# Half of a graph kernel's block loads moved from SyncE's queue to GpSimd's

### What does this kernel compute?

```python
# x: (2048, 512) f32, adj: (2048, 2048) f32
def adjacent_mat(adj):
    adj = adj + jnp.eye(adj.shape[0], dtype=adj.dtype)
    deg = jnp.sum(adj, axis=1)
    dinv = jnp.where(deg > 0, deg ** (-0.5), 0.0).astype(adj.dtype)
    return dinv[:, None] * adj * dinv[None, :]
A_c = jax.lax.stop_gradient(A)                 # A = Coefficient2 = adj
adj = adjacent_mat((A_c + A_c.T) * 0.5)
y = Coefficient2 @ adj
y = y @ x
return _layernorm(x + y, axis=-1)
```

### What was edited?

Of each part of each block load, quadrants 0 and 1 stay on SyncE's queue at their old places; quadrants 2 and 3 are issued by GpSimd, with semaphores of their own (`odd_in`), inside the loop in which it makes dinv: groups 4, 8 and 12 ahead of its work for tiles 2, 4 and 9, the latter two behind the same waits that SyncE has. `turn` waits for both semaphores. The scratch for dynamic DMAs grows from 1024 to 2048.

```diff
+        odd_in = {(first, part): sem(f"odd_in{first}_{part}") for first in GROUPS for part in range(2)}
...
+        def quadrant(first, part, q):
+
+            rows = slice(part * HALF, (part + 1) * HALF)
+            c0 = first * P + P * q
+            dst = AT[Q * q:Q * (q + 1), first * N:(first + 4) * N].rearrange(
+                "p (b e) -> p b e", e=P)[:, part * HALF // Q:(part + 1) * HALF // Q, :]
+            return dst, adj[rows, c0:c0 + P].rearrange("(b r) c -> r b c", r=Q)
...
             def load_block(first, part):
-                rows = slice(part * HALF, (part + 1) * HALF)
-                for q in range(4):
-                    c0 = first * P + P * q
-                    dst = AT[Q * q:Q * (q + 1), first * N:(first + 4) * N].rearrange(
-                        "p (b e) -> p b e", e=P)[:, part * HALF // Q:(part + 1) * HALF // Q, :]
-                    src = adj[rows, c0:c0 + P].rearrange("(b r) c -> r b c", r=Q)
-                    sp.dma_start(dst, src).then_inc(block_in[first, part], 16)
+                for q in range(2):
+                    sp.dma_start(*quadrant(first, part, q)).then_inc(block_in[first, part], 16)
...
+            def load_block(first, part):
+                for q in range(2, 4):
+                    pool.dma_start(*quadrant(first, part, q)).then_inc(odd_in[first, part], 16)
+
             for t in range(NB):
                 c = slice(t, t + 1)
+                if t == 2:
+                    load_block(4, 0)
+                    load_block(4, 1)
+                if t == 4:
+                    pool.wait_ge(tr_copied, CHUNKS * NATURAL)
+                    load_block(8, 0)
+                    load_block(8, 1)
+                if t == 9:
+                    pool.wait_ge(prod_done, step_end(Z_LAST[7]))
+                    load_block(12, 0)
+                    load_block(12, 1)
                 if t >= NATURAL:
                     pool.wait_ge(inv_done, t + 1)
...
-                dve.wait_ge(block_in[group_of(t), part], 64)
+                dve.wait_ge(block_in[group_of(t), part], 32)
+                dve.wait_ge(odd_in[group_of(t), part], 32)
                 v = turned_rows(t, part * HALF, (part + 1) * HALF)
                 nc.vector.transpose(v, v).then_inc(turned[t], 1)
...
-    nc = bacc.Bacc("TRN2", target_bir_lowering=False, num_devices=1, dynamic_dma_scratch_size=1024)
+    nc = bacc.Bacc("TRN2", target_bir_lowering=False, num_devices=1, dynamic_dma_scratch_size=2048)
```

### What did one profiled run look like?

How to read it: one execution, slowest core, us unless ns; L and a number is a source line. 1 busy time by engine, 2 the same in 40 slices (tenths; PEclk the granted TensorE clock), 3 DMA queues, 4 the chain that set the end, 5 groups by cost and what they waited for, 6 DMA issues and landing times.

```text
span 394.5 us, 4403 instructions
## 1 busy us (share of the span) xinstructions
PE 371.9 (94%) x1664; PEld 305.0 (77%) x1664; DVE 240.9 (61%) x469; ACT 118.4 (30%) x212; POOL 31.6 (8%) x59
## 2 busy tenths in 40 slices
PE   6979999799999999698999999999999999999993
PEld 6867887587888778586888888888888888888882
DVE  1588837767687993756749915735454444555554
ACT  3546701236223312232156521222212222112210
POOL 1000001420065200152000000000000000000000
PEclk9999999899999999899999999999999999999998
DMA  7999999999999939860011000310011111111102
GB/s 216 337 345 230 204 206 228 211 202 204 231 228 203 209 52 218 181 160 1 2 27 53 1 2 1 108 53 27 28 53 53 55 53 54 55 53 53 51 28 83
DMA packets 43220, 46.94 MB, mean 119 GB/s; under 512 B 1600, under 2 KB 34368, under 8 KB 41280
## 3 DMA queue, kind: packets, MB, share of 16 engines
q1 hardware_dynamic: 43200, 46.67, 51.3%
HBM read 42.47 MB, written 4.19 MB: 118 GB/s over the span
## 4 chain that ended last, share of the span: by engine, by line
PE 75%; DMA 10%; DVE 7%; SPq 4%; ACT 2%; issue 1%; DVEq 0%; ACTq 0%
PE bank L962 15%; PE bank L961 15%; PE bank L960 15%; PE bank L912 10%; PE bank L906 9%; PE bank L909 9%; DMA strip<-in_adj 5%; SPq L265 3%; DMA AT<-in_adj 3%; DMA col<-in_adj 3%; DVE strip L560 2%; DVE AT L557 1%; PE bank L879 1%; DVE SL L616 1%; ACT SH L394 1%
## 5 line engine op out<-in xcount | busy, mean ns | idle before, releaser
L960 PE MATMUL bank<-UH,ATH 128*128 128x512 f32 x256 | 99.6, 389 | 0.0
L961 PE MATMUL bank<-UL,ATH 128*128 128x512 f32 x256 | 99.6, 389 | 0.0
L962 PE MATMUL bank<-UH,ATL 128*128 128x512 f32 x256 | 99.6, 389 | 0.0
L912 PE MATMUL bank<-ZH,SL 128*128 128x512 f32 x232 | 92.2, 397 | 5.7 <-DVE SL L616 5.7
L909 PE MATMUL bank<-ZL,SH 128*128 128x512 f32 x232 | 92.0, 396 | 2.8 <-DVE ZL L622 2.8
L906 PE MATMUL bank<-ZH,SH 128*128 128x512 f32 x232 | 91.8, 396 | 0.6 <-DVE part L634 0.6
L794 DVE TENSOR_TENSOR ATL<-AT,ATH 128x512 fp32r<-128x512 f32 x64 | 41.4, 688 | 72.1 <-ACT ATH L429 72.1
L429 ACT ACTIVATE ATH<-AT 128x512 fp32r<-128x512 f32 x64 | 36.9, 623 | 84.5 <-PE bank L962 80.7
L912 PEld LDWEIGHTS bank<-ZH,SL 128*128 128x128 f32 x232 | 44.4, 191 | 17.2 <-DVE SL L616 8.1
L560 DVE SCALAR_TENSOR_TENSOR strip<-strip,AT 128x2048 f32<-128x2048 f32 (+1 forms) x19 | 37.1, 1955 | 32.0 <-DMA strip<-in_adj 24.2
L960 PEld LDWEIGHTS bank<-UH,ATH 128*128 128x128 f32 x256 | 48.1, 188 | 10.0
(11 more groups left out here) (53 smaller groups left out, 210.6 us busy)
## 6 DMA issues: line engine op xcount, KB each, us to landing
strip<-in_adj SPq DMA_DIRECT2D x15, 1024.0 KB, 12.2
AT<-in_adj SPq DMA_DIRECT2D x24, 512.0 KB, 10.3
XZ<-in_x SPq DMA_DIRECT2D x18, 256.0 KB, 8.5
xr<-in_x SPq DMA_DIRECT2D x16, 256.0 KB, 2.7
out<-outr SPq DMA_DIRECT2D x16, 256.0 KB, 2.0
col<-in_adj SPq DMA_DIRECT2D x3, 1024.0 KB, 10.0
col<-in_adj SPq DMA_DIRECT2D x4, 256.0 KB, 5.3
strip<-in_adj SPq DMA_DIRECT2D x4, 256.0 KB, 5.9
```

The source lines that it names most:

```text
L912: nc.tensor.matmul(banks[b][:, :], wl, ZH[zs][:, :], start=False, stop=stop).then_inc(prod_done, 1)
L960: nc.tensor.matmul(bank[:, :], wh, UH[:, k, :], start=opens and n == 0, stop=False)
L961: nc.tensor.matmul(bank[:, :], wh, UL[:, k, :], start=False, stop=False)
L962: last = nc.tensor.matmul(bank[:, :], wl, UH[:, k, :], start=False, stop=ends)
```

### How long did it take before?

| | |
|---|---|
| Measured time, median of 2 runs | 390.91 us (389.96 to 391.87) |
| Span of the profiled execution (its own time) | 394.5 us |
| TensorE busy, share of the span | 371.9 us (94%) |
| VectorE busy | 240.9 us (61%) |
| ScalarE busy | 118.4 us (30%) |
| GpSimd busy | 31.6 us (8%) |
| q1, the hardware queue: packets, MB | 43200, 46.67 MB |
| Block loads, median from issue to landing | 10.3 us, 24 of 512 KB |

### What happened to the run time?

The kernel now needs 14.4% more time.

| | before | after |
|---|---|---|
| Measured time, median of 2 runs | 390.91 us (389.96 to 391.87) | 448.30 us (448.21 to 448.39) |
| Ratio | | 1.1441, 95% interval 1.1363 to 1.1519 |
| Span of the profiled execution | 394.5 us | 446.4 us |
| Mean granted TensorE clock | 0.987 | 0.933 |

The change cost 57 us. The profiled execution of the kernel before took some 5 us longer than the two measured ones (an estimate, from a measured time being 1.8 us above its span), so the two traces are 51.9 us apart and not 57.

What follows compares the result with a forecast made beforehand. The prediction took TensorE as the bound, with little room, and the chain from step 17 to the end; 391 + 10 (step 17's wait) + 2 (near tile 4's dinv) - 3 (faster loads) = 400 us, range 390 to 412.

Steps and rivals of the forecast that it cites:

- GpSimd's order of work: Before step 17: tile 9's dinv, with 1.5 us of slack, must follow step 15 and four issues, some 11.5 us late.
- Four issues ahead of tile 9's dinv take 10 us: Group 12's four 512 KB loads: issuing taken as 10 us, so step 17 waits 10 us for ZL.
- a bound of 19 us: Four issues before tile 9's dinv: 2 MB at half of 217 GB/s, if issuing waits for earlier loads to drain.
- The eight issues for groups 4 and 8 end near tile 4's dinv, 1 to 3 us lost: At tile 4: loads issued for groups 4 and 8 end near its dinv and may add 1 to 3 us.
- 2 to 3 us back from faster block loads: Odd half of group 8 no longer waits behind SyncE's strips, though its bytes compete with group 4: gain 2 to 3 us.
- The lower clock: A little time at a lower clock, with TensorE's 9.1 us of waits (45 to 205 us), all that could come back.
- The other side: Issuing costs GpSimd 1 us a load, two queues fill the DMA engines: about 385 us; over 2% faster given 0.06.

### Why was the prediction right about the direction and far off in the size?

**The main cause.** The change lets GpSimd issue half of the block loads inside the loop in which it makes dinv. GpSimd's program stands still at an issue until the load before it has landed, and the small operations that make dinv stand behind the issues in that program. TensorE then waits for dinv: once for 28.7 us (tile 4, behind the eight loads of groups 4 and 8) and once for 22.5 us (tile 9, behind the four of group 12). These two make 51.2 us; between 45 and 205 us all of TensorE's waits grew from 9.1 to 53.0 us, and its busy time, at a lower clock, grew by 4.9. That is nearly all of the 51.9 us between the two traces; the measured times are 57 us apart. In the first wait 25.2 us are dinv's place in line, from its reciprocal at 75.8 us to its start at 100.97; the reciprocal itself came 10.1 us later than in the kernel before, behind late data. With dinv made on VectorE and all loads left as the change has them, the ratio to the kernel before falls from 1.144 to 1.039 (1.022 to 1.055), so about 73% of the loss, some 41 us, is dinv's place in line. (That is less than 51.2, since late data take the place of a part of these waits once they go: TensorE then still waits 10.6 us for tile 4.) With dinv on GpSimd as in the change, but only group 4's loads issued there, the last issue ended before tile 4's reciprocal was ready, and TensorE waited for ZH, which is made with dinv, 0.5 us in place of 28.7. Making dinv on VectorE in the kernel before cost nothing (388.1 and 391.5 us beside 389.5 to 394.3).

**That GpSimd's order of work is the price: right.** The prediction saw that tile 9's dinv, with 1.5 us to spare, would stand behind four issues. With only group 12 put back on SyncE's queue the wait of 22.5 us was gone, and the kernel took 423.1 us (one run) in place of 448.3.

**Four issues ahead of tile 9's dinv take 10 us, and TensorE waits as long: wrong, they took 24.6** (151.16 to 175.75 us), and TensorE waited 22.5. The prediction had named the right mechanism, issuing that waits until earlier loads have drained, with a bound of 19 us, and then took a middle between that and SyncE's issue time without a row for it. Even the bound was short. Only one 512 KB load was under way at a time, and the first three landed in 9.2, 8.1 and 5.6 us; each next issue began 0.3 us after that.

**The eight issues for groups 4 and 8 end near tile 4's dinv, 1 to 3 us lost: this is the step that failed most.** They ended at 100.9 us, 35 us after dinv's start in the kernel before (65.81), and TensorE waited 28.7. The prediction priced GpSimd's queue at half of 217 GB/s; at that price the eight loads, 4.2 MB, take 39 us and end near 62. It got far less. The queues of the changed kernel between 23 and 103 us (packets, MB, time of the packets as a share of 16 engines):

```profile
q1 hardware_dynamic: 12126, 12.42, 76.1%
q0 software_dynamic: 1090, 4.01, 24.0%
```

4.01 MB in 80 us are 50 GB/s, a quarter of what the engines moved. For most of that time SyncE's queue had loads of its own in line. When it had none, a GpSimd load landed in 5.2 to 5.6 us, else in 8 to 12.5. The bytes did not trickle at a quarter of the rate. Of the load issued at 81.18 nothing moved until 87.5, while SyncE's queue filled the engines, and then all of it moved within 3.8 us. The queues between 81.2 and 87.5 us, where GpSimd's has no packet and so no row, and between 87.5 and 91.3:

```profile
q1 hardware_dynamic: 2129, 1.27, 112.3%
...
q0 software_dynamic: 144, 0.52, 65.1%
q1 hardware_dynamic: 633, 0.32, 44.8%
```

All nine loads issued beside SyncE's show it: no byte moved for 3 to 6 us after the issue. The three with SyncE's queue empty had their first after 1.5 to 1.8. Why a load lies that long the runs do not show. So the price of an issue is the landing of the load before it, beside what the other queue has in line, and not the 0.8 us of the issue row. Loads cut in halves showed it too: three were issued in a row within 2.1 us, yet dinv came only 3.7 us earlier and the kernel took 442.8 us (one run).

The Trainium skill, page "DMA: Bandwidth & Descriptors", section "SWDGE vs HWDGE vs iDMA", says that GpSimd's cores write the descriptors into rings in SBUF and that the DMA engines take turns between queues. That halves go out three at a time where wholes go out one at a time agrees with a ring of limited room. Taking turns did not come out as equal shares here: 24.0% to 76.1%, with stretches of SyncE's packets alone ahead of each load.

**VectorE as a rival cause of the slow issues.** Each of the twelve issues took 0.79 to 0.97 us, and they also came 8 to 12 us apart where VectorE was nearly idle (4.55 of 29 us between 74 and 103). So VectorE's work did not hold those. The Trainium skill, page "SBUF — State Buffer", in the box on the "DVE blocks DMA" trap, tells of descriptors that GpSimd cannot write while VectorE runs in its two-port mode; the trace does not show it as what set the gaps here.

**2 to 3 us back from faster block loads: wrong, nothing came back.** The DMA engines were already full (DMA share 1.08 between 45 and 72 us in the kernel before), and a second queue moved no more: 206 GB/s between 23 and 103 us, where the kernel before moved 222. With dinv on VectorE and all loads as in the change, VectorE still waited 20.05 us for group 4's quadrants and TensorE 10.6 us behind it. With dinv on VectorE and group 4 back on SyncE's queue the kernel was still 2.7% slower than before (1.5% to 3.9%). TensorE then waited 7.9 us for ZL, which VectorE formed behind a strip's sum that waited for the strip. This late data is the smaller part of the loss, some 10 to 15 us; how it divides between late quadrants, late strips and the early start of group 8 stays open.

**The lower clock: not in the sum.** During both waits the granted clock fell to 1.2 GHz, the lower level, after TensorE had been idle. It stayed there when work began again, as the stretch behind the first wait shows:

```profile
103.00:110.00 7.00, 6.60 (x14) 4.59 (x15) 5.86 (x11) 1.65 (x3) 4.54 (x5) 0.50 0.14 29
110.00:116.00 6.00, 6.00 (x27) 4.89 (x27) 4.57 (x9) 1.76 (x3) 3.90 (x5) 0.98 0.00 0
```

Some 14 matmuls in 7 us where 27 fit in 6 at the full clock: about 3.5 us more behind the first wait, and about 2 behind the second (178 to 182 us at 0.50). This is about what TensorE's busy time grew by, 4.9 us.

**The other side,** that issuing costs GpSimd little and two queues keep the DMA engines fuller: an issue row did take only 0.8 us, but GpSimd stood still between the rows, and the engines moved less and not more (206 GB/s against 222).

### What carries over to other kernels?

Before loads are moved to an engine that also computes, write down what stands behind them in that engine's program, and take as the price of an issue the landing of the load ahead of it, as here with 512 KB loads, not the time of the issue row. Look at how full the DMA engines are: here they were full, and a second queue with one load under way got a quarter of them, not half, and added no bandwidth. Small operations on a critical chain should not stand behind loads in their engine's program. Moving them to another engine took back about 73% of the loss here; placing them ahead of the loads in the program was not tried.

### What did the runs show that was not expected?

A GpSimd load of 512 KB was served alone in its queue, with each next issue 0.3 us after the landing before, while loads of 256 KB went out three at a time. Beside SyncE's loads GpSimd's queue moved 50 GB/s of 206, and its 512 KB took 8 to 12.5 us to land; with SyncE's queue empty they took 5.2 to 5.6. Of each longer landing 3 to 6 us passed before the first byte moved. One cause hid most of another: VectorE waited 13.85 us for the late data of group 4 in the changed kernel, and 20.05 once dinv was made on VectorE, but only then did it cost TensorE 10.6 us.
